# Attention scores from two fp32r parts with two heads stacked in the rows, and value matmuls in pairs of steps

## What was changed

Query and key are cut into two fp32r parts (a rounded one and the rest), and three products of parts are stacked, so that a head fills 48 rows instead of 96, plus two rows of the maximum instead of three. Two heads lie one above the other, at rows 0 and 64 of one tile. Matmuls that stand next to each other in the queue take heads from different halves. Matmuls narrower than 256 columns are widened to 256. The row tiles are ordered by query tile first and by head second. The value matmuls of two steps are issued together in every second step, and there are four buffers of probabilities. In the projection ScalarE's copy and GpSimd's subtraction that made the second and third part are gone; VectorE's subtraction writes the second part itself. VectorE's chain that splits the maximum has three instructions instead of six. The rows of ones come by DMA from one small tile. The parts in device memory are 4 bytes wide, two to a value, where they were 2 bytes, three to a value. Two tiles of expert weights are allocated after the attention instead of ahead of it.

```diff
-PARTS = 3
+PARTS = 2
-TERMS = [(0, 0), (0, 1), (1, 0), (1, 1), (0, 2), (2, 0)]
+TERMS = [(0, 0), (0, 1), (1, 0)]
...
-        parts = two("parts", [P, MC, PARTS, CHUNK], BF16)
+        parts = two("parts", [P, MC, PARTS, CHUNK], F32R)
...
-                        pool.wait_ge(mid_done, PRIME + n * MC + m + 1)
-                        nc.gpsimd.tensor_tensor(parts[s][:, m, 2, :], rest[m % 2][:, :], parts[s][:, m, 1, :],
-                                                ALU.subtract).then_inc(lo_done, 1)
...
-                    nc.scalar.copy(parts[s][:, m, 1, :], rest[m % 2][:, :]).then_inc(mid_done, 1)
...
-                        nc.vector.scalar_tensor_tensor(out=rest[m % 2][:, :], in0=qk[m % 2][:, :],
+                        nc.vector.scalar_tensor_tensor(out=parts[s][:, m, 1, :], in0=qk[m % 2][:, :],
...
-HALVES = [(3, 0), (0, 0), (7, 0), (6, 1), (4, 0), (1, 0), (5, 0), (5, 1), (7, 1), (2, 0), (6, 0), (4, 1)]
-TILES = [(h, qt, half) for h in range(4) for qt, half in HALVES]
+HALVES = [(3, 0), (2, 0), (1, 0), (0, 0), (7, 1), (6, 1), (5, 1), (4, 1), (4, 0), (5, 0), (6, 0), (7, 0)]
+TURNED_HEADS = (0, 2, 1, 3)
+ROW_HEADS = (1, 3, 0, 2)
+TILES = [(h, qt, half) for qt, half in HALVES for h in ROW_HEADS]
+NARROW = 2 * P
+GROUP = 64
+PAIRS = 2
+NPROBS = 4
...
-        qst = [sb(f"qst{q}", [STACK + MAXROWS, 4, L], BF16) for q in range(QUADS)]
-        kst = [sb(f"kst{q}", [STACK + MAXROWS, 4, L], BF16) for q in range(QUADS)]
+        qst = [sb(f"qst{q}", [P, PAIRS, L], F32R) for q in range(QUADS)]
+        kst = [sb(f"kst{q}", [P, PAIRS, L], F32R) for q in range(QUADS)]
...
+        def rows_of(h, count):
+            return slice(GROUP * (h % 2), GROUP * (h % 2) + count), h // 2
...
-                    nc.tensor.matmul(bank[:, 0:width], qst[q][0:STACK, h, qt * P:(qt + 1) * P],
-                                     kst[q][0:STACK, h, k0:k0 + width], start=True, stop=True).then_inc(score_done, 1)
+                    wide = max(width, NARROW)
+                    part, pair = rows_of(h, STACK)
+                    nc.tensor.matmul(bank[:, 0:wide], qst[q][part, pair, qt * P:(qt + 1) * P],
+                                     kst[q][part, pair, k0:k0 + wide], start=True, stop=True).then_inc(score_done, 1)
...
-                    for h in range(4):
-                        m = 4 * s + h
+                    for n, h in enumerate(TURNED_HEADS):
+                        m = 4 * s + n
...
-                            nc.tensor.matmul(scoreT[m % NTURNED][:, off:BANK], kst[q][:, h, j * P:(j + 1) * P],
-                                             qst[q][:, h, qc * BANK + off:(qc + 1) * BANK],
+                            low = min(off, BANK - NARROW)
+                            part, pair = rows_of(h, STACK + MAXROWS)
+                            nc.tensor.matmul(scoreT[m % NTURNED][:, low:BANK], kst[q][part, pair, j * P:(j + 1) * P],
+                                             qst[q][part, pair, qc * BANK + low:(qc + 1) * BANK],
...
-                        if h == 2 and s >= LAG and exists(i, unit):
-                            values(u, q, s - LAG)
-                        if h == 2 and s < LAG and exists(i, unit - 1):
-                            values(u - 1, (unit - 1) % QUADS, NS + s - LAG)
+                        if n == 2 and s % 2 == 1:
+                            for past in (s - LAG - 1, s - LAG):
+                                if past >= 0 and exists(i, unit):
+                                    values(u, q, past)
+                                if past < 0 and exists(i, unit - 1):
+                                    values(u - 1, (unit - 1) % QUADS, NS + past)
...
-                    if step == 3:
-                        nc.vector.tensor_copy(maxparts[:, 1, :, :], maxrest[:, :, :]).then_inc(max_step, 1)
-                    if step == 4:
-                        nc.vector.tensor_tensor(maxrest[:, :, :], maxrest[:, :, :], maxparts[:, 1, :, :],
-                                                ALU.subtract).then_inc(max_step, 1)
-                    if step == 5:
-                        nc.vector.tensor_copy(maxparts[:, 2, :, :], maxrest[:, :, :]).then_inc(max_step, 1)
```

More of the change, by code:

```diff
@@ L75, in parts @@
     def parts(g, m):
-        return g.split[:, m, :], g.split[:, MATS + m, :]
+        return (g.split[:, m, :], g.split[:, 2 + m, :]) if m < 2 else (g.late[:, 0, :], g.late[:, 1, :])
 def build_constants(nc, ctx, g):
@@ L92, in _ @@
             nc.gpsimd.memset(g.ident[:, :], 0.0).then_inc(filled, 1)
[L93 to L98, removed]
+            pool.wait_ge(filled, 1)
+            nc.gpsimd.affine_select(out=g.ident[:, :], in_=g.ident[:, :], compare_op=ALU.not_equal, fill=1.0,
+                                    base=0, pattern=[[-1, P]], channel_multiplier=1).then_inc(cut, 1)
+            pool.wait_ge(cut, 1)
 BITS = 30
@@ L150, in build_project @@
                      for s in range(2)] for n in (2, 3)]
-        rest = two("rest", [P, CHUNK])
-        parts = two("parts", [P, MC, PARTS, CHUNK], BF16)
+        parts = two("parts", [P, MC, PARTS, CHUNK], F32R)
         vrow = two("vrow", [P, TPC, H, VW])
@@ L314, in body @@
                     n = i * 2 + s
-                    for m in range(MC):
-                        if 1 <= m <= KC and more:
-                            low_rows(n + 1, i + s, 1 - s, m - 1)
-                        pool.wait_ge(mid_done, PRIME + n * MC + m + 1)
-                        nc.gpsimd.tensor_tensor(parts[s][:, m, 2, :], rest[m % 2][:, :], parts[s][:, m, 1, :],
-                                                ALU.subtract).then_inc(lo_done, 1)
+                    if more:
+                        for c in range(KC):
+                            low_rows(n + 1, i + s, 1 - s, c)
                 for c in range(KC):
@@ L361, in query_key @@
                 def query_key(n, s, m):
-                    pe.wait_ge(rest_done, PRIME + n * MC + m - 1)
+                    pe.wait_ge(lo_done, PRIME + n * MC + m - 1)
                     cols = slice((m % KC) * P, (m % KC + 1) * P)
@@ L393, in _ @@
                 nc.tensor.matmul(counted[:, :], ones[:, :], count[:, :], start=True, stop=True).then_inc(count_done, 1)
-                pe.wait_ge(rest_done, PRIME + 2 * B * MC)
+                pe.wait_ge(lo_done, PRIME + 2 * B * MC)
                 for n, marks in enumerate((ties, kept)):
@@ L695, in sem @@
             return primed[-1]
-        qst = [sb(f"qst{q}", [STACK + MAXROWS, 4, L], BF16) for q in range(QUADS)]
-        kst = [sb(f"kst{q}", [STACK + MAXROWS, 4, L], BF16) for q in range(QUADS)]
+        qst = [sb(f"qst{q}", [P, PAIRS, L], F32R) for q in range(QUADS)]
+        kst = [sb(f"kst{q}", [P, PAIRS, L], F32R) for q in range(QUADS)]
         vst = [sb(f"vst{q}", [P, QT, 4 * VW], F32) for q in range(QUADS)]
-        probs = [sb(f"probs{n}", [P, 4, BANK], F32) for n in range(3)]
+        probs = [sb(f"probs{n}", [P, 4, BANK], F32) for n in range(NPROBS)]
         rowmax = [sb(f"rowmax{n}", [P, 2, 4, QT], F32) for n in range(2)]
-        maxrest = sb("maxrest", [P, 4, QT], F32)
-        maxparts = sb("maxparts", [P, MAXROWS, 4, QT], BF16)
-        maxturned = sb("maxturned", [MAXROWS * 4 * QT, P], BF16)
+        maxparts = sb("maxparts", [P, MAXROWS, 4, QT], F32R)
+        maxturned = sb("maxturned", [MAXROWS * 4 * QT, P], F32R)
         outT = [sb(f"outT{n}", [P, BANK], F32) for n in range(2)]
@@ L711, in build_attend @@
         small = psum("small", [P, TPC, P])
-        smallb = small[:, 0, :].bitcast(BF16)
+        turned_max = small[0:MAXROWS * 4 * QT, 0, :]
         sent = ctx.enter_context(nc.semaphore("sent"))
@@ L719, in build_attend @@
         causal = g.queue[:, 0:BANK // D, :].rearrange("p t d -> p (t d)")
+        ones = g.queue[0:PAIRS * L // P, BANK // D, 0:P]
         expert_in = [ctx.enter_context(nc.semaphore(f"expert_in{m}")) for m in range(2)]
@@ L740, in build_attend @@
         heads_out = [sem(f"heads_out{n}") for n in range(2)]
-        LOADS = 2 * len(TERMS) + 1
-        MAXSTEPS = 6
+        ones_in = sem("ones_in")
+        LOADS = 2 * 2 * len(TERMS) + 1
+        MAXSTEPS = 3
+        def rows_of(h, count):
+            return slice(GROUP * (h % 2), GROUP * (h % 2) + count), h // 2
         def slots(eng, slot):
@@ L757, in load_term @@
             st, part = (qst, kst)[side], TERMS[n][side]
-            eng.dma_start(st[q][n * DH:(n + 1) * DH, :, :],
-                          g.qk_parts[side, part, 4 * DH * q:4 * DH * (q + 1), bass.ds(i * L, L)].rearrange(
-                              "(h d) t -> d h t", d=DH)).then_inc(stack_in[q], 16)
+            for a in range(2):
+                eng.dma_start(st[q][GROUP * a + n * DH:GROUP * a + (n + 1) * DH, :, :].bitcast(F32),
+                              g.qk_parts[side, part, 4 * DH * q:4 * DH * (q + 1), bass.ds(i * L, L)].rearrange(
+                                  "(h a d) t -> a d h t", a=2, d=DH)[a]).then_inc(stack_in[q], 16)
         with nc.Block() as block:
@@ L774, in max_rows @@
```

(79 more changed lines are left out.)

23 lines of the change are left out of this document (7 added, 16 removed).

## The computation

```python
q = jnp.einsum('bld,dhe->blhe', x, Wq)
k = jnp.einsum('bld,dhe->blhe', x, Wk)
v = jnp.einsum('bld,dhe->blhe', x, Wv)
a = jnp.einsum('bqhd,bkhd->bhqk', q, k) / Dh ** 0.5
a = jnp.where(mask, a, NEG_INF)          # causal, mask is lower triangular
a = jax.nn.softmax(a, axis=-1)
o = jnp.einsum('bhqk,bkhd->bqhd', a, v)
return jnp.einsum('blhe,hed->bld', o, Wout)
```

## Where the time went without the edit

| | before |
|---|---|
| median of 3 runs | 1394.76 us (1393.32 to 1396.11) |
| the profiled execution's own time | 1390.35 us |
| its span | 1388.6 us |
| TensorE (PE) busy | 1249.5 us, 90% |
| its weight loads (PEld) | 885.3 us, 64% |
| VectorE (DVE) busy | 1006.1 us, 72% |
| ScalarE (ACT) busy | 701.1 us, 50% |
| GpSimd (POOL) busy | 338.7 us, 24% |

### Its profile

The page is one execution under the profiler, slowest core; times in us unless marked ns, Lnnn a source line. Parts: engine busy times, 40 slices in busy tenths (PEclk is TensorE's granted clock), DMA queues, the critical chain, the costliest instruction groups (busy, mean ns, idle before and its releaser), DMA issues. The chain is left out here.

```text
span 1388.6 us, 23173 instructions
## 1 busy us (share of the span) xinstructions
PE 1249.5 (90%) x8203; PEld 885.3 (64%) x8203; DVE 1006.1 (72%) x2607; ACT 701.1 (50%) x1462; POOL 338.7 (24%) x378
## 2 busy tenths in 40 slices
PE   6777547999999999999789999999978789999997
PEld 6666412333333333333289999999967778888887
DVE  7799967999999999988045564555633478888873
ACT  3355302777777777787644454455523433333332
POOL 1066471112111122277400000000030444444110
PEclk9999855999999999999989999999989899999999
DMA  8067798354566446621133123331220712222100
GB/s 299 2 154 177 162 157 166 51 79 63 75 85 87 67 63 84 84 66 52 56 141 129 50 92 118 130 129 39 103 99 32 219 31 62 69 69 70 37 16 31
DMA packets 119443, 128.28 MB, mean 92 GB/s; under 512 B 45140, under 2 KB 96022, under 8 KB 119328
## 3 DMA queue, kind: packets, MB, share of 16 engines
q1 hardware_dynamic: 112704, 112.37, 35.6%
q0 software_dynamic: 6144, 13.65, 3.6%
q10 hardware_dynamic: 480, 0.79, 0.4%
HBM read 85.08 MB, written 44.43 MB: 93 GB/s over the span
## 5 line engine op out<-in xcount | busy, mean ns | idle before, releaser
L964 ACT ACTIVATE probs<-scoreT 128x512 f32<-128x512 f32 (+3 forms) x768 | 329.1, 496 | 127.4 <-PE scoreT L918 122.0
L873 PE MATMUL score<-kst,qst 96*128 96x512 bf16 (+3 forms) x768 | 253.1, 345 | 28.8 <-DMA vst<-v_rows 22.7
L989 DVE CUSTOM_DVE_ANT_0 score<-score,queue 128x512 f32<-128x512 f32 (+3 forms) x512 | 245.4, 506 | 42.1 <-PE score L873 36.4
L918 PE MATMUL scoreT<-qst,kst 99*128 99x512 bf16 (+3 forms) x768 | 240.6, 333 | 10.1 <-issue 6.0
L918 PEld LDWEIGHTS scoreT<-qst,kst 99*128 99x128 bf16 x768 | 74.7, 99 | 189.8 <-ACT probs L964 135.1
L993 DVE TENSOR_REDUCE rowmax<-score 128x1 f32<-128x512 f32 x256 | 175.6, 686 | 6.8 <-PE score L873 6.7
L899 PE MATMUL outps<-probs,vst 128*17 128x512 f32 (+3 forms) x1536 | 161.9, 493 | 2.4 <-POOL probs L839 1.7
L839 POOL TENSOR_SCALAR_AFFINE_SELECT probs<-probs 128x512 f32<-128x512 f32 x128 | 81.9, 640 | 330.7 <-ACT probs L964 330.6
L873 PEld LDWEIGHTS score<-kst,qst 96*128 96x128 bf16 x768 | 76.1, 99 | 92.0 <-DMA vst<-v_rows 23.1
L1300 ACT CAST hhi<-hidden 128x320 fp32r<-128x320 f32 x128 | 59.0, 461 | 125.4 <-DVE hidden L1355 125.4
L1359 DVE TENSOR_TENSOR hlo<-hidden,hhi 128x320 fp32r<-128x320 f32 x128 | 65.1, 509 | 77.8 <-ACT hhi L1300 77.8
(11 more groups left out here) (287 smaller groups left out, 3226.8 us busy)
## 6 DMA issues: line engine op xcount, KB each, us to landing
qk_parts<-parts SPq DMA_DIRECT2D x32, 384.0 KB, 2.7
qst<-qk_parts SPq DMA_DIRECT2D x96, 128.0 KB, 7.4
kst<-qk_parts SPq DMA_DIRECT2D x90, 128.0 KB, 7.9
fresh<-in_L_ffn_wg SPq DMA_DIRECT2D x8, 1024.0 KB, 7.1
fresh<-in_L_ffn_wu SPq DMA_DIRECT2D x8, 1024.0 KB, 9.1
raw<-in_L_ffn_wd SPq DMA_DIRECT2D x8, 1024.0 KB, 11.3
queues<-zeros SPq DMA_DIRECT2D x10, 512.0 KB, 7.1
queue<-queues SPq DMA_DIRECT2D x8, 640.0 KB, 5.1
```

The lines of the kernel that those rows point to most:

```text
L873: nc.tensor.matmul(bank[:, 0:width], qst[q][0:STACK, h, qt * P:(qt + 1) * P], kst[q][0:STACK, h, k0:k0 + width], start=True, stop=True).th ...
L918: nc.tensor.matmul(scoreT[m % NTURNED][:, off:BANK], kst[q][:, h, j * P:(j + 1) * P], qst[q][:, h, qc * BANK + off:(qc + 1) * BANK], start ...
L964: nc.scalar.activation(probs[s % 3][:, h, off:BANK], scoreT[m % NTURNED][:, off:BANK], ACT.Exp).then_inc(exp_done, 1)
L989: nc.vector.tensor_tensor_reduce(out=bank, in0=bank, in1=causal[:, BANK - width:BANK], scale=1.0, scalar=-3e38, op0=ALU.add, op1=ALU.max, ...
```

## Forecast, written ahead of the run

In the attention TensorE was the tighter engine with VectorE close beneath; with shorter scores VectorE would set the pace. Some 14 units x 1.8 = 25 us plus 3 us for the last two make 28 us: 1367 us, between 1348 and 1386.

## Timing with the edit

| | before | after |
|---|---|---|
| median | 1394.33 us (1393.32 to 1396.11, 4 runs) | 1563.0 us (1555.61 to 1565.75, 4 runs) |
| ratio | 1 | 1.12 (95% interval 1.1155 to 1.1244) |
| span of the profiled execution | 1388.6 us | 1558.6 us |
| one unit in the middle of the attention | 28.5 us | 41.0 us |

The kernel became 12% slower. The whole difference lies in the attention. A handy mark there is ScalarE's copy of the turned maximum, which comes once a unit. The first of them stands at 217.18 us before and at 215.28 us after, so the projection and the start take the same time. From the first to the sixteenth copy it is 441.6 us before and 595.2 us after (+153.6), and from the last one to the end 729.8 and 748.1 us (+18.3, of which 16.6 lie before the last value matmul, in the drain of the last units).

What follows compares the result with a forecast made beforehand.

Steps and rivals of the forecast that it cites:

- fp32r costs no more per column than bf16, and the heads in the two halves overlap: Attention scores: fp32r costs no more per column; if head pairs overlap, a full step's scores fall from 1.6 to about 0.9 us.
- TensorE is the tighter engine, so halving its score work lets VectorE set the pace: Middle of the attention: TensorE needs clearly less than VectorE, which then sets the pace; a unit goes from 28.5 to 26.7 us.
- The clock stays full: Middle of the attention: the profile before was read at full clock; the prediction gives no term for a change of clock.
- Paired values cost 0.9 us of waiting a unit: Attention: paired values hold TensorE about 2 us, longer than VectorE's backlog of at most three tiles; about 0.9 us waiting allowed.
- The order of the row tiles: Attention: the prediction has no term and no size for it.
- Three instructions fewer for the maximum, 0.6 us off VectorE's work in a unit: Attention: VectorE loses three instructions of the maximum, 0.24 + 0.19 + 0.18 = 0.6 us a unit, leaving 25.8 us of work.
- The last two units get 3 us shorter: End of the attention: two units without row tiles fall from TensorE's pace towards ScalarE's, 2 x 1.5 = 3 us.
- Nothing in the projection: Projection: the removed work lies on ScalarE and GpSimd, beside VectorE's chain of counts; put at zero.
- The way to the other side: no overlap of the halves, 1408 us: Attention: row halves do not overlap, with two further costs; a unit about 29.4 us, kernel 1408 us; chance of slower 0.09.
- paired values starve VectorE: Attention, part of the 1408 us rival: paired values starve VectorE, no separate size; chance of slower 0.09.
- the widened narrow matmuls: Attention, part of the 1408 us rival: they cost 16 x 0.05 = 0.9 us a unit; chance of slower 0.09.

## Review

### Why the prediction was wrong

The forecast was 1367 us, from 28.5 to 26.7 us a unit, since TensorE's score time would halve and VectorE would then set the pace. Measured were 1563.0 us and 41.0 us a unit.

**The main cause is TensorE's granted clock.** In the middle of the attention it fell from 1.00 to about 0.67. The trace of the changed kernel places the loss in the stretches of scores: there the clock fell behind 3 to 4 us of stacked scores that waited for buffers, and in its steady units it came back only soon after a run of value matmuls. With every score matmul issued twice, everything else as in the change, the clock was back at 1.00, a unit took 35.0 instead of 41.0 us, and the kernel 1505.14 instead of 1563.0 us: faster with more work. As the doubled scores are added work, that bounds the clock's share from below at 6.0 of the 12.5 us that a unit lost. The changed kernel's own units took 34.5 us at a clock of 0.90, 38.3 us at 0.76 and 41.0 us at 0.67; drawn on to 1.00 they come to about 32 us, an estimate, which leaves the clock about 9 of the 12.5 us. Against the new schedule with the old scores (32.4 us a unit at a clock of 0.98) the gap is 8.6 us. What the lower clock does to unchanged work was seen in the change with values in every step and mixed tiles: 29.6 us a unit at 1.00, 44.9 us at 0.52. Half the rows alone do not let the clock go, as the doubled scores lie on half the rows too; whether the overlap or the waits between the scores do is not shown. The Trainium skill, "TensorE: Matmul & The Clock Gate", section "What's actually happening", has the lower rate as the default that activity releases; the run with doubled scores agrees (0.67 to 1.00).

**The rest is the new schedule, at nearly full clock.** Pairing the value matmuls alone took the kernel before from 28.5 to 31.4 us a unit, the new order of row tiles alone to 30.6 us, both together to 32.4 us, and the kernel to 1466.37 us.

The steps of the prediction, one by one:

- *fp32r costs no more per column than bf16, and the heads in the two halves overlap.* Both right where the buffers are free. A pair of 512-wide scores was issued every 0.23 us at full clock, where two bf16 matmuls took 0.44 us.
- *TensorE is the tighter engine, so halving its score work lets VectorE set the pace.* The first half held: in the kernel before, 512-wide score matmuls start 0.22 us apart with hardly a gap. The second half was wrong, even at full clock. With the new scores, values in every step and a clock of 1.00, a unit took 30.4 us while VectorE worked 26.41 us of it. Added up from start to start, its score matmuls held TensorE 19.4 us, where they had held it 18.0 us in the kernel before. What the overlap saves turned into waiting: the weight loads of the scores waited 13.3 us of that unit for ScalarE or VectorE to free a buffer, against 8.9 us before. Turned scores and row tiles stand in turn in TensorE's queue, so one that waits for ScalarE also holds back the row tile that VectorE needs, and the reverse; that this is why VectorE does not set the pace is argued, not shown.
- *The clock stays full.* Not argued at all, only carried over from the kernel before, where it was 1.00. It was 0.67 to 0.70, and this is the step that cost most.
- *Paired values cost 0.9 us of waiting a unit.* Mis-sized: 2.9 us, by pairing alone on the kernel before at full clock. VectorE waited 1.38 us behind one run of paired values, and 4.8 us a unit for row tiles, against 1.7 us before.
- *The order of the row tiles* was left out of the sum. It costs 2.1 us a unit on the kernel before; with wide and narrow tiles mixed again beside the new scores and values in every step, a unit at full clock was 0.8 us shorter.
- *Three instructions fewer for the maximum, 0.6 us off VectorE's work in a unit.* The three are gone (0.5 us in a unit of the kernel before), but the work did not fall to 25.8 us: it was 26.32 us a unit before, 26.41 us with the new scores at full clock and values in every step, and 26.71 us in the whole change. VectorE was not what a unit waited for in any case.
- *The last two units get 3 us shorter.* Wrong: from the last copy of the turned maximum to the last value matmul it was 31.4 us before and 48.0 us after.
- *Nothing in the projection.* Right: the first copy of the turned maximum came at 217.18 us before and at 215.28 us after.
- *The way to the other side: no overlap of the halves, 1408 us.* The side was right, the main mechanism was not. Without the overlap (neighbours in the same half) the kernel took 1547.6 us, not more than with it. That paired values starve VectorE, which it also named, is true, at 2.9 us a unit; the widened narrow matmuls, the only part with a price (16 x 0.05, which is 0.8 and not 0.9 us), were not measured alone. No rival had the clock in it.

What stays open is the unit of the whole change at full clock without added work: no unit ran so, and the 32 us are drawn from units at lower clocks. Nor is it settled what a better mix of schedule and new scores would reach: with values in every step and mixed tiles a unit was 29.6 us at full clock, still above the 28.5 us of the kernel before.

### What to carry to other kernels

Before crediting a saving on TensorE, ask what it will be doing in the time that is saved, and look for the granted clock in that stretch: if the shortened work only waits for buffers in between, the clock can halve there and take more than the saving (28.5 to 41.0 us a unit here), while the busy share still shows 97%. A busy share made of overlapping durations does not tell an engine that is full from one that waits in between; look at the distance between starts (0.22 us from score to score before, up to 0.6 us after). A schedule that collects work of one kind (values in pairs, narrow tiles together) has to be priced against the few buffers of the engines that wait for the other kind.

### What the runs showed of the hardware

- With an fp32r matmul of 512 columns on all rows between pairs on half the rows, it was 0.43 us from the start of the pair to that matmul and 0.43 us from there to the next pair, against 0.23 us from pair to pair. The Trainium skill, "TensorEngine Tiling (Array Packing)", section "Key Properties", says that a change of tiling mode drains TensorE; this trace agrees.
- At full clock a weight load of 128 columns took 98 ns in bf16 and 183 to 184 ns in fp32r. That it cost time here was not shown: the pairs still followed each other at 0.23 us.
- The clock stood at its lower level while TensorE was shown busy without a gap (from 490 to 492 us of the kernel after, 2.00 of 2.00 us), so a full busy row is no sign of a full clock. It had fallen at 488.9 us, behind scores between which TensorE was shown busy 1.67 of 2.00 us (486 to 488 us), and it was back at 492.3 us, soon after a run of values.
